# The last block of an eight-block layer: second output halves of two FFNs by token tile

## The diff under test

For the last block alone, the second output half of each FFN runs all eight weight tiles for one token tile before the next token tile begins. Behind the first FFN each tile gets its own statistics and roots; tiles 0 to 2 are transposed and evacuated as one group, tile 3 as another. Behind the second FFN `finish` normalises and stores each tile; the last tile in two halves, on VectorE. The roots of a statistics group are tracked per token tile. In all blocks a ScalarE table load is issued ahead of the waits of the operation that needs it, and the eight weight loads of a half are created ahead of its matmuls. A path for casting that was not in use is removed.

```diff
 def run(self, name, eng, sems):
     for it in self.seq[name]:
+        if it.pre is not None:
+            eng.preload_act_table_set(TABLES[it.pre])
         for s, v in it.waits:
             eng.wait_ge(sems[s], v)
-        if it.pre is not None:
-            eng.preload_act_table_set(TABLES[it.pre])
...
-                      T(f"rs{g}", [128, 16], F32), Cell())
+                      T(f"rs{g}", [128, 3, TT], F32), [Cell() for _ in range(TT)])
...
+            last = b == NB - 1
+
+            def finish(j, key):
+                rs_dve("D", key, j, j + 1)
+                parts = 1 if j < TT - 1 else 2
+                for h in range(parts):
+                    sl = slice(h * D // parts, (h + 1) * D // parts)
+                    cells = accc[p][j][4 // parts * h:4 // parts * (h + 1)]
+                    op("pool" if parts == 1 else "dve", lambda e, sl=sl: e.tensor_scalar(
+                        out=acc[p][j][:, sl], in0=acc[p][j][:, sl],
+                        scalar1=stt["D"][2][:, j, 0:1], scalar2=stt["D"][4][:, 0, j:j + 1],
+                        op0=OP.subtract, op1=OP.mult),
+                       r=[stt["D"][3][j], stt["D"][5][j]], w=cells,
+                       cost=3.9 if parts == 1 else 0.6, key=key)
+                    outc = Cell()
+                    op("sp", lambda e, sl=sl: e.dma_start(
+                        out=out_h[512 * b + 128 * j:512 * b + 128 * (j + 1), sl],
+                        in_=acc[p][j][:, sl]), r=cells, w=[outc], dma=524e3 / parts,
+                       semof=lambda h=h: f"o{p}{j}{h}", key=key, cost=0.06)
             for hf in range(2):
                 pss = [Tile(psp, 1, "O") for _ in range(TT)]
-                for q in range(8):
-                    kk = B + 75.0 + 37.5 * hf + 4.7 * q
-                    wt = wload(n2, 8 * hf + q, kk, first)
-                    for j in range(TT):
...
+                byj = last and hf == 1
+                H0 = B + 75.0 + 37.5 * hf
+                wts = [wload(n2, 8 * hf + q, H0 + (2.0 if byj else 4.7) * q, first)
+                       for q in range(8)]
+                steps = [(q, j) for q in range(8) for j in range(TT)]
+                if byj:
+                    steps.sort(key=lambda x: (x[1], x[0]))
+                for n, (q, j) in enumerate(steps):
+                    wt = wts[q]
...
+                    if byj and which == 1:
+                        finish(j, kk + 0.3)
             if which == 0:
-                rs_act("C", E_ + 1.0, phE, second=True)
...
+                runs = [(0, TT)] if not last else [(0, TT - 1), (TT - 1, TT)]
+                for a, z in runs:
+                    E1 = E_ + 1.0 if not last else H0 + 9.4 * z + 0.4
+                    n = 128 * (z - a)
+                    if last:
+                        for j in range(a, z):
+                            rs_act("C", H0 + 9.4 * (j + 1) + 0.3, phE, True, j, j + 1)
+                    else:
+                        rs_act("C", E1, phE, True)
...
+                    per = min(KT, 1024 // n)
+                    pst = [Tile(psp, 1, "T") for _ in range(-(-KT // per))]
...
+                    for c in range(KT):
+                        op("act", lambda e, c=c, a=a, n=n, per=per, pst=pst: e.activation(
+                            out=TC[:, 512 * c + 128 * a:512 * c + 128 * a + n],
...
-            else:
+            elif not last:
                 rs_dve("D", E_ + 2.0)
```

More of the change, by code:

```diff
@@ L23 @@
 NWT = 10
-CAST = "dma"
 TABLES = {"E": "natural_log_exp_and_others", "S": "silu_and_others"}
@@ L378, in build_program @@
         tmp = Pool("tm", [T(f"tm{i}", [128, 512], F32) for i in range(2)])
-        wtp = Pool("wt", [T(f"wt{i}", [128, 2048], BF16) for i in range(NWT)], caps={"G": 4})
+        wtp = Pool("wt", [T(f"wt{i}", [128, 2048], BF16) for i in range(NWT)])
         ident = T("identsb", [128, 128], BF16)
@@ L480, in wload @@
             quant = n in ("w1", "w2")
[L481 to L485, removed]
-            else:
[L487 to L504, removed]
+            op("pool", lambda e: e.dma_start(out=wt.t[:], in_=src[i]), w=[wt],
+               dma=1048e3, semof=lambda: f"sw{wt.slot}", cost=1.2, key=kl)
             if quant:
@@ L516, in wload @@
                        r=[sel[m // 16], sr.cells[c0 // D]], w=[ps], cost=0.22, key=kl + 15.0)
-                    sg, ap = srcs[u // 2]
-                    op("dve", lambda e, u=u, ap=ap, ps=ps: e.scalar_tensor_tensor(
+                    op("dve", lambda e, u=u, ps=ps: e.scalar_tensor_tensor(
                         out=wt.t[:, 512 * u:512 * (u + 1)],
-                        in0=ap(u // 2)[:, 512 * (u % 2):512 * (u % 2 + 1)],
+                        in0=wt.t[:, 512 * u:512 * (u + 1)],
                         scalar=-128.0, in1=ps.t[:], op0=OP.add, op1=OP.mult),
-                       r=[sg, ps], w=[wt], cost=0.65, key=kl + 18.0)
+                       r=[wt, ps], w=[wt], cost=0.65, key=kl + 18.0)
             op("sp", lambda e: e.dma_start(out=scr[i], in_=wt.t[:]), r=[wt], w=[cell],
@@ L535, in aggr, with rs_act @@
                r=bsc[j], w=[mvc[j]], cost=0.15, key=key)
-        def rs_act(g, key, phase, second=False):
+        def rs_act(g, key, phase, second=False, a=0, z=TT):
             mv, mvc, rs, rsc = stt[g][2:]
-            op("act", lambda e: e.activation(out=rs[:, 0:4], in_=mv[:, :, 1], func=AF.Ln,
-                                             bias=e5), r=mvc + [ec], w=[rsc],
+            mvc, rsc = mvc[a:z], rsc[a:z]
+            op("act", lambda e: e.activation(out=rs[:, 0, a:z], in_=mv[:, a:z, 1], func=AF.Ln,
+                                             bias=e5), r=mvc + [ec], w=rsc,
@@ L541, in rs_act @@
                tab="E", phase=phase, cost=0.2, key=key)
-            n = 4
             if second:
[L544 to L549, removed]
+                op("act", lambda e: e.activation(out=rs[:, 1, a:z], in_=mv[:, a:z, 1],
+                                                 func=AF.Ln, scale=1.0 + EPS5, bias=e52),
+                   r=mvc + [ec], w=rsc, tab="E", phase=phase, cost=0.2, key=key)
@@ L550, in rs_act, with rs_dve @@
+            n = 2 if second else 1
+            op("act", lambda e: e.activation(out=rs[:, 0:n, a:z], in_=rs[:, 0:n, a:z],
+                                             func=AF.Exp, scale=-0.5), r=rsc, w=rsc,
                tab="E", phase=phase, cost=0.2, key=key)
-        def rs_dve(g, key):
+        def rs_dve(g, key, p=0, z=TT):
             mv, mvc, rs, rsc = stt[g][2:]
-            v, y, a = rs[:, 4:8], rs[:, 0:4], rs[:, 8:12]
-            o = lambda fn: op("dve", fn, r=[rsc], w=[rsc], cost=0.1, key=key, lat=0.15)
-            op("dve", lambda e: e.tensor_scalar(out=v, in0=mv[:, :, 1], scalar1=EPS5,
+            mvc, rsc = mvc[p:z], rsc[p:z]
+            v, y, a = rs[:, 1, p:z], rs[:, 0, p:z], rs[:, 2, p:z]
+            o = lambda fn: op("dve", fn, r=rsc, w=rsc, cost=0.1, key=key, lat=0.15)
+            op("dve", lambda e: e.tensor_scalar(out=v, in0=mv[:, p:z, 1], scalar1=EPS5,
@@ L557, in rs_dve @@
                                                 scalar2=None, op0=OP.add),
-               r=mvc, w=[rsc], cost=0.1, key=key, lat=0.15)
+               r=mvc, w=rsc, cost=0.1, key=key, lat=0.15)
             o(lambda e: e.tensor_single_scalar(out=a.bitcast(I32), in_=v.bitcast(I32),
@@ L573, in norm_z @@
             op("dve", lambda e: e.tensor_scalar(
-                out=z.t[:], in0=src, scalar1=mv[:, j, 0:1], scalar2=rs[:, off + j:off + j + 1],
-                op0=OP.subtract, op1=OP.mult), r=scells + [mvc[j], rsc], w=[z],
+                out=z.t[:], in0=src, scalar1=mv[:, j, 0:1], scalar2=rs[:, off, j:j + 1],
+                op0=OP.subtract, op1=OP.mult), r=scells + [mvc[j], rsc[j]], w=[z],
                cost=0.75, key=key)
@@ L795, in stage_F, with pe @@
                 pss = [Tile(psp, 1, "O") for _ in range(TT)]
-                for q in range(8):
-                    kk = B + 75.0 + 37.5 * hf + 4.7 * q
-                    wt = wload(n2, 8 * hf + q, kk, first)
-                    for j in range(TT):
[L800 to L810, removed]
+                byj = last and hf == 1
[7 more added lines that the diff above has]
+                    wt = wts[q]
+                    def pe(e, q=q, j=j, wt=wt, pss=pss):
+                        for u in range(4):
+                            m = 4 * q + u
+                            i_ = e.matmul(
+                                pss[j].t[:],
+                                hid[:, 512 * m + 128 * j:512 * m + 128 * (j + 1)],
+                                wt.t[:, 512 * u:512 * (u + 1)],
+                                start=(m == 0), stop=(m == FT - 1))
+                        return i_
+                    op("pe", pe, r=[wt] + hidc[4 * q:4 * q + 4], w=[pss[j]], cost=0.87,
+                       key=H0 + 4.7 / TT * n)
                 for j in range(TT):
                     kk = B + 75.0 + 37.5 * (hf + 1) - 3.0 + 1.1 * j
+                    if byj:
```

(38 more changed lines are left out.)

## What the kernel has to compute

```python
def attn(x):                                   # an RWKV block
    xn = ln(x); xp = shift(xn)                 # previous token
    k, v = mix_k(xn, xp) @ Wk, mix_v(xn, xp) @ Wv
    r = sigmoid(mix_r(xn, xp) @ Wr)
    x = x + r * wkv(k, v) @ Wo                 # wkv: a scan along the tokens
    yn = ln(x); yp = shift(yn)
    kk = square(relu((0.5*yn + 0.5*yp) @ Wfk)) # 1024 -> 4096
    return x + sigmoid(yn @ Wfr) * (kk @ Wfv)  # 4096 -> 1024   (first FFN)

def ffn(x):                                    # second FFN
    h = ln(x)
    y = silu(h @ dequant(fc1_q, fc1_scales) + fc1_bias)
    return x + 0.5 * (y @ dequant(fc2_q, fc2_scales) + fc2_bias)

x = layernorm(x + attn(x))
x = layernorm(x + ffn(x))
```

## Where the time went without the edit

| | us |
|---|---|
| median of 3 runs (lowest to highest) | 2660.25 (2659.51 to 2664.43) |
| the profiled execution's own time | 2686.79 |
| its span on the slowest core (all cores 2655.3 to 2685.2) | 2685.2 |
| PE busy (matmul) | 2473.5 (92%) |
| DVE busy | 1216.0 (45%) |
| ACT busy | 687.7 (26%) |
| POOL busy | 382.5 (14%) |

### One profiled run, no edit

How to read it: one execution, slowest core, us unless ns; L and a number is a source line. 1 busy time by engine, 2 the same in 40 slices (tenths; PEclk the granted TensorE clock), 3 DMA queues, 4 the chain that set the end, 5 groups by cost and what they waited for, 6 DMA issues and landing times.

```text
span 2685.2 us, 33223 instructions; the slowest of 8 cores (2655.3 to 2685.2 us)
## 1 busy us (share of the span) xinstructions
PE 2473.5 (92%) x11648; PEld 1126.9 (42%) x11648; DVE 1216.0 (45%) x2202; ACT 687.7 (26%) x1092; POOL 382.5 (14%) x184
## 2 busy tenths in 40 slices
PE   2789887889999999999999999999999999999895
PEld 1344333333444444444444444444444444444342
DVE  5763646446434455337434455337434455312201
ACT  1332122013132322313132322314132322312130
POOL 1100230002030202102030202102030202102212
PEclk9899898779999999999999999999999999999898
DMA  8979876745445454455435444455445444445341
GB/s 208 211 190 226 200 165 142 180 127 197 154 134 186 154 174 138 149 181 180 153 130 188 168 155 142 149 181 180 150 134 188 167 152 141 153 149 182 110 156 47
DMA packets 119185, 434.28 MB, mean 162 GB/s; under 512 B 13552, under 2 KB 13552, under 8 KB 119024
## 3 DMA queue, kind: packets, MB, share of 16 engines
q1 hardware_dynamic: 106928, 388.12, 42.7%
q0 software_dynamic: 12096, 44.05, 10.5%
HBM read 415.33 MB, written 60.82 MB: 177 GB/s over the span
## 4 chain that ended last, share of the span: by engine, by line
PE 80%; DVE 8%; issue 5%; ACT 3%; DMA 2%; POOL 2%; DVEq 0%; POOLq 0%; SPq 0%; ACTq 0%
PE ps L607 45%; PE ps L803 32%; POOL acc L865 2%; DVE acc L642 1%; DVE wt L518 1%; ACT TC L849 1%; DVE z L573 1%; PE ps L587 1%; DMA x<-xcore 1%; DVE mr L647 1%; ACT TA L595 1%; PE ps L773 1%; PE ps L513 1%; DVE tm L816 0%; DVE bsC L529 0%
## 5 line engine op out<-in xcount | busy, mean ns | idle before, releaser
L803 PE MATMUL ps<-wt,hid 128*128 128x512 bf16 x4096 | 933.3, 385 | 14.8 <-DVE wt L518 11.0
L803 PEld LDWEIGHTS ps<-wt,hid 128*128 128x128 bf16 x4096 | 403.7, 99 | 512.6 <-issue 67.6
L607 PE MATMUL ps<-TC,wt 128*128 128x512 bf16 x1984 | 447.5, 383 | 19.3 <-DVE wt L518 16.8
L607 PE MATMUL ps<-TB,wt 128*128 128x512 bf16 x1984 | 445.7, 382 | 0.0
L607 PEld LDWEIGHTS ps<-TC,wt 128*128 128x128 bf16 x1984 | 194.3, 99 | 260.7 <-issue 35.3
L607 PEld LDWEIGHTS ps<-TB,wt 128*128 128x128 bf16 x1984 | 195.2, 98 | 237.2 <-issue 13.1
L788 ACT ACTIVATE hid<-ps,vec 128x512 bf16<-128x512 f32 x256 | 175.4, 687 | 392.0 <-PE ps L607 391.8
L607 PE MATMUL ps<-acc,wt 128*128 128x512 bf16 x1024 | 242.0, 387 | 34.4 <-DVE acc L642 34.4
L865 POOL TENSOR_SCALAR acc<-acc,mvD,rsD 128x1024 f32<-128x1024 f32 x32 | 125.5, 3933 | 953.9 <-DVE rsD L567 953.9
L855 POOL TENSOR_SCALAR acc<-acc,mvC,rsC 128x1024 f32<-128x1024 f32 x32 | 137.6, 4306 | 866.2 <-DVE z L573 866.2
L781 ACT ACTIVATE hid<-ps 128x512 bf16<-128x512 f32 x256 | 152.1, 596 | 321.2 <-PE ps L607 319.6
(11 more groups left out here) (92 smaller groups left out, 1709.6 us busy)
## 6 DMA issues: line engine op xcount, KB each, us to landing
wt<-s_w SPq DMA_DIRECT2D x224, 512.0 KB, 3.8
wt<-s_fk SPq DMA_DIRECT2D x112, 512.0 KB, 4.5
wt<-s_fv SPq DMA_DIRECT2D x112, 512.0 KB, 3.7
wt<-s_kv SPq DMA_DIRECT2D x56, 512.0 KB, 4.3
x<-xcore SPq DMA_DIRECT2D x32, 512.0 KB, 7.3
wt<-q POOLq DMA_DIRECT2D x32, 512.0 KB, 8.6
s_w<-wt SPq DMA_DIRECT2D x32, 512.0 KB, 5.9
out<-acc SPq DMA_DIRECT2D x32, 512.0 KB, 3.1
```

Source lines behind the costliest of these rows:

```text
L607: i_ = e.matmul(ps.t[:], lhs(k), rhs(k), start=(k == 0), stop=(k == KT - 1))
L803: i_ = e.matmul(pss[j].t[:], hid[:, 512 * m + 128 * j:512 * m + 128 * (j + 1)], wt.t[:, 512 * u:512 * (u + 1)], start=(m == 0), stop=(m == ...
```

## Timing with the edit

New time over old: 0.9952, so close to no change.

The changed kernel took 2650.09 us (median); the ratio to the kernel before is 0.9952, 95% interval 0.9935 to 0.9968: faster by about 13 us. Forecast were 23 us, a time of 2637 us and a range of 2628 to 2647 us. The ratio compares executions in the faster of the two states that both kernels show, more of them than the three that gave 2660.25 us, and so says a little more than the 10 us between the medians.

A forecast was written before the change was run, and what follows sets the result against it. At both places an engine chain that nothing overlaps, not TensorE throughput, was taken to bound the kernel. Gains of 16 us at the end and 7 us between the FFNs gave 2660 - 23 = 2637 us, range 2628 to 2647.

The forecast's parts named there:

- The step that failed: Behind the second FFN: passes of about 6.9 us per token tile let GpSimd, 3.8 us per operation, finish three tiles under them.
- The end: From TensorE's last matmul to the end of the span: about 13 us instead of 29, a gain of 16 us.
- The second term: At the end of the kernel: 7 us behind the last store remain.
- Between the FFNs: Last block, first FFN to second: only the last tile's chain left, 8 us plus 1.5 us; net gain 7 us.
- queueing: Between the last block's FFNs: about 1.5 us more for the first three tiles' evacuations in the same queue.
- The terms of that chain: Last tile between the FFNs: statistics 2.4, roots 1.1, z 0.9, transposes 0.9, eight narrow evacuations 2.6 us; 8 us.
- The transposes inside the passes: First FFN's output passes, last block: transposes of three tiles, under 3 us, stand inside and may wait for their z.
- The 1.28 us table load: Between the last block's FFNs the load goes ahead of its wait; loads in other blocks lie beside TensorE work, counted nothing.
- The way to a slower kernel: Both last-block output halves: late weight tiles, six loads of 3.8 us each, add 46 us, giving 2683 us; slower 0.02.

## Afterwards

### Why the forecast missed

**The main cause.** The change made the kernel faster by about 13 us (ratio 0.9952, interval 0.9935 to 0.9968) because the last block lost 14.8 us, 12.4 of them behind the last matmul, where 29.1 us became 16.7. It did not gain the forecast 23 us because its halves by token tile did not run tile by tile: the scheduler, which counts 0.25 us between two steps on one accumulator, put tiles 0 and 1 on TensorE in turn, then 2 and 3 in turn. With that latency set to zero for these steps, and nothing else changed, the VectorE operations that read out each finished tile came 6.9 us apart instead of in pairs every 13.8 us, the last block took 185.5 us instead of 199.2, and the ratio was 0.9888 (0.9867 to 0.9909).

**The step that failed** is "with a pass per token tile three tiles are normalised and stored under later passes". The sort and the keys in the diff were taken for the order on the queue. With pairs, tile 2 ended with tile 3, and GpSimd's normalisation of tile 2, at 2637.85 to 2641.63 us, was the last work of the span. Two tiles, not three, were done under later passes.

**The end, 29 to 13 us forecast, 16.7 measured.** The forecast had two terms: 6.3 us for the last tile's statistics, root and two halves, and 7 us from the last normalisation to the end of the span. The first belongs to the order that was meant. In pairs the work behind the last matmul took 9.5 us (2632.14 to 2641.63); with the true order it took 6.2 us (last matmul at 2624.86, last VectorE operation done at 2631.02). The second term, carried over from the kernel before, was 7.2 us in the changed kernel, but 3.5 us with the true order, so that this end came out at 9.6 us. Why it shrank is open.

**Between the FFNs, a net gain of 7 us forecast, 2.4 measured.** The forecast let only the last tile's chain stand in the open, with 1.5 us for queueing. In pairs, tile 2's chain stood in the open too: its z (the normalised tile) was held back by GpSimd (2.77 us; 0.81 us with GpSimd kept idle, which shortened the block by 2.3 us), tile 3's accumulation waited behind that z on VectorE, and its roots behind eight evacuations on ScalarE. With the true order the net gain was 9.0 us (184.9 to 175.9 us from the start of the first FFN's output matmuls to the second's last).

**The terms of that chain were about right.** The forecast put statistics at 2.4, roots at 1.1, z at 0.9, transposes at 0.9 and eight narrow evacuations at 2.6 us, with the queueing 9.5 us, and called them quarters of the rows before; those rows show neither the statistics nor the transposes, the roots are taken whole, and a quarter of the evacuations is 1.4 us. With the true order they took 2.7, 1.0, 0.8, 1.0 and 2.9 us, and TensorE was at full pace 9.1 us after its last output matmul (2505.88 to 2514.93), where the kernel before took 19.3 us. The transposes inside the passes were put at nearly 3 us; the passes grew by 1.3 us.

**The forecast of 23 us is not the worth of the order that was meant either.** That order shortened the block by 28.4 us: the end gave 3.5 us more than the 16 forecast, the place between the FFNs 2 us more than the 7.

**The 1.28 us table load** was sized rightly: issued ahead in the kernel before, and nothing else changed, it shortened the last block by 1.2 us. That the loads in the other blocks give nothing is neither shown nor refuted: that run's ratio was 0.9978 (0.9944 to 1.0011). Creating the weight loads ahead was not tried alone.

**The way to a slower kernel**, late weight tiles in a pass that needs all eight (46 us by the forecast), did not come about: the first FFN's output matmuls took 56.2 us against 55.3 before, and 16 transposes that used to stand behind them are in the 56.2; the second FFN's 256 took 55.42 us without a gap.

### What to carry to other kernels

Where a list scheduler makes the queues, an order written into the source with sorts and keys is a wish: read the queue, or the spacing of the evacuations that each tile's last step releases, before pricing what an order brings. A latency that such a model counts between steps of one accumulator is enough to braid two tiles together, and then both finish late. At the end of a kernel, and in a gap between dependent stages, what counts is when the last but one tile is done; it must clear every in-order queue before the last one needs it.

### What the runs showed of the hardware

A VectorE operation that writes a z tile (1024 elements, f32 to bf16) took 0.81 us alone and 2.77 us when it came up at 2507.58 us, during a GpSimd operation that ran to 2509.79 us; it ended 0.56 us behind that. The Trainium skill, "SBUF — State Buffer", section "Who interferes with whom", has the port pair that VectorE and GpSimd share as an exclusive lock; the wait in this trace agrees with it. Not every VectorE operation waited: the accumulation and the statistics kept their 0.69 us beside GpSimd operations (to 2505.13 us, and from 2510.52 us on):

```profile
2497.17 7.96 POOL L873 TENSOR_SCALAR acc<-acc,mvC,rsC 128x1024 f32<-128x1024 f32 x2 [79.57 <-DVE z L550]
...
2504.59 0.69 DVE L823 SCALAR_TENSOR_TENSOR acc<-tm,acc 128x512 f32<-128x512 f32 x1
...
2510.52 4.08 POOL L873 TENSOR_SCALAR acc<-acc,mvC,rsC 128x1024 f32<-128x1024 f32 x1 [0.73 <-DVE z L550]
2511.05 0.69 DVE L505 BATCH_NORM_STATS2 bsC<-acc 128x6 f32<-128x512 f32 x1
```

The 0.25 us that the scheduler counts between two steps on one accumulator has no counterpart in the traces: the second FFN's 256 output matmuls took 55.42 us with two tiles in turn, and 55.42 us with the eight steps of a tile in a row (the profile models the ends of matmuls).

The end of the span keeps a wait that no theory here had. SyncE's waits near the end, the changed kernel first, then the one in which the scheduler's latency was zero and the tiles ran one by one (who waited, for whom, us in total, times, longest):

```profile
SPq L351 <- PEq L351: 4.3, 1, 4.3
```

```profile
SPq L351 <- PEq L351: 1.1, 1, 1.1
```

SyncE waited for TensorE's queue at the program's end for 4.3 us, as in the kernel before (4.4 us), and for 1.1 us where the last work came sooner after the last matmul (6.2 us instead of 9.5 us). That is 3.2 of the 7.1 us between 16.7 and 9.6. What sets this wait was not tried and stays open.
